# Inverting the row sums of attention: VectorE's reciprocal, or a logarithm and an exponential on ScalarE with a refinement on VectorE

### What is the reference?

```python
scores = einsum('btqhd,btkhd->bthqk', qh, kh) / sqrt(dh) + key_bias
attn = softmax(scores, axis=-1)              # exp(scores - max) / row sum
out = einsum('bthqk,btkhd->btqhd', attn, vh).reshape(B, T, L, c)
out = out @ w_out.T + b_out
x = x + out                                  # x -> _gn(x) ahead of both layers
x = x + sweeps(_gn(x))                       # down, up, right, left
```

### Which lines change?

For the first twelve queries, ScalarE takes the logarithm of the row sums `S` and the exponential of its negative, which gives a first inverse `r`, behind the exponentials of slot 11. VectorE then makes `-S r` (in place, in PSUM) and `O r` in slot 12, and `(2 - S r)(O r)` in slot 13, in place of two reciprocals of half the columns each and one product. The last query keeps its reciprocals.

```diff
-INVERT_AT, DIVIDE_AT, ... = (11, 12), 13, ...
+LOGARITHM_AT, INVERT_AT, DIVIDE_AT, ... = 11, 12, 13, ...
 # ScalarE, slot s, behind the exponentials, g, hi parts
+                p = query_at(s, LOGARITHM_AT)
+                if p is not None and not last_query(p):
+                    act.wait_ge(s_d, PRODUCTS0[p + 1])
+                    at_least(act, s_rf, 2 * p)
+                    nc.scalar.activation(recip[:, :], ps_o[p % 2][:, L:2 * L], ACT.Ln).then_inc(s_lg, 1)
+                    act.wait_ge(s_lg, p + 1)
+                    nc.scalar.activation(recip[:, :], recip[:, :], ACT.Exp, scale=-1.0).then_inc(s_rg, 1)
 # VectorE, slot s, behind the row maxima
-                for half in range(2):
-                    p = query_at(s, INVERT_AT[half])
-                    if p is not None and not last_query(p):
-                        lo = L // 2 * half
-                        if half == 0:
-                            dve.wait_ge(s_d, PRODUCTS0[p + 1])
-                            at_least(dve, s_n, p)
-                        vec.reciprocal(recip[:, lo:lo + L // 2], ps_o[p % 2][:, L + lo:L + lo + L // 2]
-                                       ).then_inc(s_rc, 1)
+                p = query_at(s, INVERT_AT)
+                if p is not None and not last_query(p):
+                    dve.wait_ge(s_rg, p + 1)
+                    at_least(dve, s_op, p - 1)
+                    vec.scalar_tensor_tensor(ps_o[p % 2][:, L:2 * L], ps_o[p % 2][:, L:2 * L], -1.0, recip[:, :],
+                                             ALU.mult, ALU.mult).then_inc(s_rf, 1)
+                    vec.tensor_tensor(attn[:, p % 2, :], ps_o[p % 2][:, 0:L], recip[:, :], ALU.mult).then_inc(s_rf, 1)
 ...
                 p = query_at(s, DIVIDE_AT)
                 if p is not None and not last_query(p):
-                    dve.wait_ge(s_rc, 2 * p + 2)
-                    at_least(dve, s_op, p - 1)
-                    vec.tensor_tensor(attn[:, p % 2, :], ps_o[p % 2][:, 0:L], recip[:, :], ALU.mult).then_inc(s_n, 1)
+                    dve.wait_ge(s_rf, 2 * p + 2)
+                    vec.scalar_tensor_tensor(attn[:, p % 2, :], ps_o[p % 2][:, L:2 * L], 2.0, attn[:, p % 2, :],
+                                             ALU.add, ALU.mult).then_inc(s_n, 1)
```

More of the change, by code:

```diff
@@ L155 @@
 TABLE_OF = [1 + t for j in range(N) for t, images in enumerate(TABLES) if images.start <= j < images.stop]
-INVERT_AT, DIVIDE_AT, PROJECT_AT, Y_AT, Y_STATISTICS_AT = (11, 12), 13, 15, 16, 17
+LOGARITHM_AT, INVERT_AT, DIVIDE_AT, PROJECT_AT, Y_AT, Y_STATISTICS_AT = 11, 12, 13, 15, 16, 17
 UNIT_SLOT = -7
@@ L428, in build @@
         s_rc = sem("row_sums_inverted")
+        s_lg = sem("logarithms_of_row_sums_made")
+        s_rg = sem("first_inverses_made")
+        s_rf = sem("refinements_made")
         s_n = sem("attention_divided")
@@ L1006, in _ @@
             dve.wait_ge(s_d, PRODUCTS0[p + 1])
-            dve.wait_ge(s_n, p)
+            dve.wait_ge(s_rf, 2 * p)
             dve.wait_ge(s_op, p - 1)
@@ L1011, in _ @@
                 vec.reciprocal(recip[:, part], ps_o[p % 2][:, L + part.start:L + part.stop]).then_inc(s_rc, 1)
-                dve.wait_ge(s_rc, 2 * p + half + 1)
+                dve.wait_ge(s_rc, half + 1)
                 vec.tensor_tensor(attn[:, p % 2, part], ps_o[p % 2][:, part], recip[:, part], ALU.mult).then_inc(s_n, 1)
```

### Where does the old version spend its time?

One profiled execution on the slowest core, in us unless ns is written; L12 is line 12 of the kernel. 1 busy time (PEld: TensorE's weight loads), 2 busy tenths in 40 slices (PEclk: granted clock), 3 DMA queues, 4 the chain that ended last, 5 costly groups with the idle time before them and its releaser, 6 DMA issues.

```text
span 399.1 us, 12678 instructions; the slowest of 8 cores (398.8 to 399.5 us)
## 1 busy us (share of the span) xinstructions
PE 384.7 (96%) x5296; PEld 310.6 (78%) x5296; DVE 311.3 (78%) x856; ACT 157.4 (39%) x344; POOL 193.6 (49%) x181
## 2 busy tenths in 40 slices
PE   8989999999999999999998799999999899999997
PEld 3556767667677767676665469999999899999996
DVE  3999888899898789989899966666666666666664
ACT  1887667657666765764566671000000000000000
POOL 8920459969999997896940001221111010123432
PEclk9999999999999999999999998888888888888887
DMA  7437775652352143221000050000000000001111
GB/s 194 137 105 154 198 198 156 152 135 55 80 134 68 41 106 84 67 67 40 2 2 3 1 179 4 2 3 3 2 3 3 2 4 2 3 4 44 45 46 45
DMA packets 14527, 25.70 MB, mean 64 GB/s; under 512 B 1746, under 2 KB 10754, under 8 KB 14342
## 3 DMA queue, kind: packets, MB, share of 16 engines
q1 hardware_dynamic: 14406, 24.88, 22.8%
q0 software_dynamic: 64, 0.02, 0.0%
HBM read 14.82 MB, written 8.00 MB: 57 GB/s over the span
## 4 chain that ended last, share of the span: by engine, by line
PE 83%; DVE 11%; ACT 2%; issue 2%; DMA 1%; SPq 0%; DVEq 0%
PE ps_t L1346 14%; PE ps_o L1346 14%; PE ps_m L1346 13%; PE ps_o L1260 10%; PE ps_m L1129 7%; PE ps_m L1118 6%; PE ps_t L1129 5%; DVE row_max L908 4%; PE ps_t L1118 4%; PE ps_o L1156 3%; PE ps_k L1194 2%; PE ps_o L1282 1%; DMA x_all<-x_dram 1%; ACT probs L811 1%; PE ps_k L1298 1%
## 5 line engine op out<-in xcount | busy, mean ns | idle before, releaser
L908 DVE TENSOR_REDUCE row_max<-ps_m 128x1 f32<-128x512 f32 (+1 forms) x133 | 81.1, 637 | 11.1 <-PE ps_m L1118 10.5
L572 POOL TENSOR_TENSOR sums<-sums,probs 128x1024 f32<-128x1024 f32 x36 | 85.7, 2381 | 5.4 <-ACT probs L811 0.5
L811 ACT ACTIVATE probs<-ps_m 128x512 f32<-128x512 f32 x116 | 66.8, 600 | 38.0 <-PE ps_m L1129 37.6
L710 POOL COPY state<-before 128x104 f32<-128x104 f32 x44 | 12.1, 274 | 132.1 <-DVE before L1073 132.1
L572 POOL TENSOR_TENSOR sums<-probs 128x1024 f32<-128x1024 f32 x22 | 52.3, 2379 | 20.0 <-ACT probs L811 20.0
L1346 PE MATMUL ps_o<-before,w_pairs 128*64 128x91 f32 x960 | 55.3, 266 | 0.0
L811 ACT ACTIVATE probs<-ps_t 128x512 f32<-128x512 f32 x76 | 45.2, 600 | 20.3 <-PE ps_t L1129 20.2
L908 DVE TENSOR_REDUCE row_max<-ps_t 128x1 f32<-128x512 f32 (+1 forms) x75 | 47.6, 637 | 6.1 <-PE ps_t L1118 5.9
L1260 PE MATMUL ps_o<-probs,v 128*32 128x256 f32 x768 | 51.8, 385 | 0.2 <-DVE y_all L1000 0.2
L1118 PE MATMUL ps_m<-kstack,qstack 96*128 96x512 f32 (+1 forms) x133 | 51.5, 400 | 0.4 <-DVE row_max L908 0.3
L1129 PE MATMUL ps_m<-qstack,kstack 98*128 98x256 f32 x232 | 51.5, 309 | 0.1
(11 more groups left out here) (153 smaller groups left out, 573.1 us busy)
## 6 DMA issues: line engine op xcount, KB each, us to landing
parts_of_k_and_q<-parts SPq DMA_DIRECT2D x24, 256.0 KB, 4.2
kstack<-parts_of_k_and_q SPq DMA_DIRECT2D x13, 256.0 KB, 3.4
qstack<-parts_of_k_and_q SPq DMA_DIRECT2D x11, 256.0 KB, 3.9
x_all<-x_dram SPq DMA_DIRECT2D x4, 512.0 KB, 8.0
w_later<-sweep_dram SPq DMA_DIRECT2D x1, 1728.0 KB, 7.7
kstack<-parts_of_k_and_q SPq DMA_DIRECT2D x13, 128.0 KB, 3.4
kstack<-parts SPq DMA_DIRECT2D x12, 128.0 KB, 3.6
qstack<-parts_of_k_and_q SPq DMA_DIRECT2D x11, 128.0 KB, 3.2
```

Source lines behind the costliest of these rows:

```text
L572: engine.tensor_tensor(sums[:, place, :], first, probs[:, tile % P_RING, :], ALU.add).then_inc(s_add[adder], 1)
L710: nc.gpsimd.tensor_copy(evens(line(d, place(d, j + 1))), by_position(before[:, k % 2, 0, :])).then_inc(s_kept, 1)
L811: nc.scalar.activation(probs[:, n % P_RING, 512 * half:512 * half + 512], bank_of(SCORES_BANK[2 * n + half])[:, :], ACT.Exp, scale=SCALE). ...
L908: vec.tensor_reduce(row_max[:, p % 2, w, half:half + 1], bank_of(ROWS_BANK[m])[:, 0:n * L], AX.X, ALU.max).then_inc(s_mr, 1)
```

### What were the times without the change?

| | before |
|---|---|
| time, median of 2 runs | 401.5 us (401.11 to 401.89) |
| the profiled execution's own time / its span | 401.44 us / 399.1 us |
| PE (TensorE matmul) busy | 384.7 us, 96% |
| DVE (VectorE) busy | 311.3 us, 78% |
| POOL (GpSimd) busy | 193.6 us, 49% |
| ACT (ScalarE) busy | 157.4 us, 39% |

### What did the forecast say?

The prediction took TensorE to bound attention, except near its end, where VectorE is nearly full. Its terms: 401.5 - 0.45 (middle) - 0.7 (end) + 0.3 (ScalarE's pair) = 400.65 us; predicted 400.7 us, range 398.8 to 402.4 us.

### What happened to the run time?

About level: a run takes 0.38% less time than it did.

| | before | after |
|---|---|---|
| time, median | 401.54 us (15 runs) | 400.31 us (16 runs) |
| ratio after / before, 95% interval | | 0.9962 [0.995, 0.9973] |
| profiled execution's own time / its span | 401.44 / 399.1 us | 399.88 / 398.1 us |
| sweeps begin (first product of the sweeps on TensorE) | 234.55 us | 232.53 us |

The change makes the kernel faster by 0.38%, about 1.5 us: clear of noise, within 2%. Medians are over all executions, while the ratios, from which such differences are worked out, leave out those in which the cores of one die ran longer than the other's at a lower granted clock. Both pages are of a core with a granted clock of 0.924 over its span.

What follows compares the result with a forecast made beforehand.

Steps and rivals of the forecast that it cites:

- TensorE sets the pace in the middle: Mid-attention, TensorE is busy 20.00 of 20 us, so nearly all of VectorE's 11.4 us relief lies off the path.
- VectorE saves 0.95 us per query: VectorE, twelve queries: loses 2.31 us of reciprocals and product, gains 1.36 us of new steps, 0.95 us less per query.
- priced at 0.475 us: VectorE's two new three-operand steps: 0.475 us each, taken from the y_all row.
- priced at roughly 0.9 us: ScalarE's logarithm and exponential of 256 columns: about 0.38 us each plus waits between, roughly 0.9 us per query.
- VectorE read the inverse in the next slot: VectorE reads the inverse a slot later, behind two row maxima, so that chain does not lengthen.
- The middle gives 0.45 us: Nine middle queries: shorter waits of TensorE's weight loads for row maxima, an estimated 0.05 us each, 0.45 us gained.
- The end gives 0.7 us: Near attention's end, VectorE nearly full: three queries could give 0.95 us each; a quarter counted, 0.7 us gained.
- ScalarE's pair costs 0.3 us: ScalarE's pair delays slot 12's exponentials, which free the ps_t bank TensorE takes again: 0.3 us charged in all.
- The margin of 1.18 us: Exponential ending at 107.96 frees the ps_t bank TensorE takes at 109.14: margin shrinks from 1.18 to some 0.3 us.
- The feared case: Slot 12's late exponentials stall TensorE 0.2 us or more in each of twelve queries, VectorE's relief yields nothing: 403.9 us.

Runs made afterwards that it cites:

- ScalarE's part alone: Kernel before plus an unused logarithm and exponential of 256 columns on ScalarE in slot 11 of twelve queries, awaited by slot 13's division: 403.45 us, ratio 1.0041.
- value copy first: Full change with ScalarE's logarithm and exponential moved from slot 11 to the head of slot 12, behind the value copy out of ps_k: 399.05 us, ratio 0.9934.

### Why the predicted time came close, and two of its terms were wrong

**The main cause.** The kernel got faster because VectorE works 1.05 us less in each of queries 9, 10 and 11, where it paces the end of attention. With the change in these three queries alone the kernel took 399.93 us against 401.63 us of before; with it in queries 0 to 8 alone, 402.41 us. With one unused reciprocal of 0.95 us put back per query, everything else as in the change, it took 402.47 us: the length of VectorE's work counts, and freeing its slot 11 alone gains nothing. ScalarE's new pair gives some of the gain back: without it, the first inverse left out, the kernel took 398.86 us.

The place can be read from the chains of waits. A chain is the work that ended last, followed back from the end. Before, VectorE carried it for 5 us ahead of query 9's output projection on TensorE (start, duration):

```profile
190.62 0.50 DVE row_max L908
191.12 0.10 issue
191.22 0.69 DVE row_max L908
...
192.19 0.87 DVE recip L986
193.05 1.14 DVE row_max L908 x2
194.19 0.55 DVE recip L986
194.73 0.23 issue
194.97 0.64 DVE row_max L908
195.61 0.04 issue
195.65 0.50 PE ps_t L1129 x2
```

After, TensorE carries the chain in the same stretch and goes straight on:

```profile
190.56 0.24 PE ps_m L1139 x2
190.80 0.23 PE ps_m L1128
191.03 0.24 PE ps_t L1139 x2
...
192.08 1.00 PE ps_o L1270 x16
...
193.50 0.43 PE ps_m L1139 x2
...
195.69 1.00 PE ps_o L1270 x16
```

With the full change, the time from query 8's output projection to query 9's fell by 1.09 us, and from there to query 10's and to query 11's by 0.72 and 0.61 us. Not all of the 1.09 us is relief in query 9: query 8's projection came 0.39 us late, and with the change in queries 0 to 8 alone that lag was gone by query 9 too, with no relief in query 9. Before, VectorE carries the chain from 182.62 to 188.13 us too, behind query 8's division; relieved of query 8's reciprocals it no longer does, which fits the lag's being made up. With the change in queries 9 to 11 alone the fall was 0.69 us. VectorE's pace does not end with the change: after it, VectorE still carries the chain from 201.35 to 209.94 us, with row maxima and the additions of exponentials that it makes for the last two queries.

**TensorE sets the pace in the middle, so most of the 11 us of relief is off the path: right.** In the kernel without ScalarE's pair, 9.5 us of relief (9 x 1.05) brought query 8's output projection 0.45 us forward, 0.58 us counted from query 0's.

**VectorE saves 0.95 us per query: close.** It saves 1.05 us. The three-operand steps were priced at 0.475 us from the step that adds the bias and x; they took 0.424 and 0.415 us. ScalarE's pair, priced at roughly 0.9 us with the wait between, took 0.83 us (107.12 to 107.95 us), and VectorE read the inverse in the next slot without waiting for it, as predicted.

**The middle gives 0.45 us: right for VectorE's relief by itself.** The way was the predicted one: from 60 to 180 us TensorE's weight loads waited 8.5 us for row maxima without the pair, and 10.5 us before. The size was an allowance that no row gave, so that it fits is in part luck. In the full change it did not show, since ScalarE's pair outweighed it there: query 8's projection came 0.39 us later.

**The end gives 0.7 us, a quarter of three times 0.95 us: this is the step that failed most.** From query 8's projection to the sweeps it gave 2.4 us in the full change and 2.2 us in the kernel with the change in these three queries alone, 70% or more of three times 1.05 us. Before, TensorE was idle for 1.28 us of 200 to 220 us and VectorE busy for 19.12 us; that row invites the reading "TensorE lacks little, so little can be won". Busy shares don't show who paces: from 180 to 200 us TensorE was busy 19.40 of 20 us before, yet the chain, which the prediction did not draw on there, spends 5 us in a row on VectorE.

**ScalarE's pair costs 0.3 us through the banks that slot 12's exponentials free: wrong in size and in mechanism.** It costs 0.84 us up to query 8 (whose projection came 0.39 us later than before with the pair and 0.45 us earlier without it) and about as much by the sweeps' start (0.90 us). It does so through the copy of the values out of PSUM, right behind it in ScalarE's queue, which ends 0.77 us later; TensorE's transposition of the row maxima writes into the bank that the copy reads and waits for it. The prediction named that copy and left out who waits for it. With the pair moved behind that copy, and the exponentials as late as before the move, the kernel took 399.05 us, as good as 398.86 us without the pair. The margin of 1.18 us at the exponentials' bank, which the prediction saw shrink to 0.3 us, shrank to 0.52 us (the exponential ends at 108.71 us, TensorE takes the bank at 109.23 us); from 60 to 180 us no product of scores waited for an exponential.

**The sum.** Predicted -0.45 - 0.7 + 0.3 = -0.85 us. By the starts of the projections and of the sweeps it was -0.45 - 2.5 + 0.9 = -2.0 us, of which about 1.5 us are left by the clock. So the gain was too small by 1.8 us and the cost by 0.6 us, and the sweeps took 0.5 us longer, which nobody predicted. That these misses offset each other in part is luck; that the forecast of 400.7 us met 400.31 us within 0.4 us is more because all of them are small against 400 us. The feared case, 403.9 us from a stall of 0.2 us in each query, did not come: the stall is there, on another wait, at under 0.1 us per query (0.84 us over nine).

ScalarE's activation table needed no change: the traces before and after have one table load each, of 1,283 ns at the start of the kernel, which already took logarithms beside its exponentials. The Trainium skill ("ScalarE: Activation LUTs", section "Step-by-step: what each stage is for") gives about 2.7 us for a load, the drain included, when the set of a function isn't active. The trace agrees that none was added, and its load took 1.28 us by itself.

### What carries over to other kernels?

Before pricing the relief of an engine that is not the busiest, read the chain of waits in each stage and not the busy shares: 1.05 us of relief per query was worth about 0.06 us in each of nine queries and 0.7 to 0.8 us in each of the last three. When work is put into an engine's queue, list what stands behind it and who waits for each item; here a copy of 0.38 us right behind it mattered and the exponentials behind that did not. Moving the new pair past that one copy took the time from 400.31 us to 399.05 us (ratios to before of 0.9962 and 0.9934).

### What did the runs show of the hardware?

- A three-operand step of VectorE with an immediate took 415 to 424 ns for 256 columns with one PSUM operand, the same as a plain product (416 ns). With a per-partition operand in its place (the step that adds bias and x) it took 476 ns in the mean of twelve. The Trainium skill ("VectorE: DVE Perf Modes", section "The TRN2 errata — SBUF-src ops pay a fixed extra latency per instruction") has (N + 151) / 0.96 ns for an fp32 add of two tensors; worked out for 256 columns that is an estimate of 424 ns, and the trace agrees within 9 ns for these steps, which have one operand in PSUM.
- A reciprocal of 128 columns took 948 to 954 ns where a product of 128 columns took 292 ns: 656 ns more, 5.1 ns per column. If the fixed part of both is the same, a reciprocal takes 5.1 ns on top of a product's 0.97 ns ((416 - 292) / 128), 6.1 ns per column. The Trainium skill ("VectorE: DVE Perf Modes", section "First, the fixed hardware budget") says that a reciprocal is an iterative divide with a repeat count of 8. Read as eight cycles per column, at the 0.96 GHz that the Trainium skill gives on that page (section "Specifications"), this would be an estimate of 8.3 ns per column; the measurement is lower, so that reading does not hold here.
- On ScalarE the logarithm out of PSUM took 385 ns and out of SBUF 414 ns, both for 256 columns.
- The sweeps, whose code no kernel changed, take 159.0 to 159.1 us before (from the first of their 60 steps to the last, by a sum that VectorE makes in each), 159.1 to 159.3 us in three of the other kernels, and 159.5 to 159.7 us in the change, with the change in queries 0 to 8 only, with ScalarE's part alone and with the value copy first. This holds, in one execution of each kernel, on each of cores 0, 3, 4, 6 and 7 whose granted clock was 0.92, so it is not chance in a single core. Most of it is one step of 60 that took 0.35 us longer, with no wait that the semaphores explain. After the change the two rows are the same instruction in the step before and in that step:

```profile
321.84 0.27 DVE L1090 TENSOR_TENSOR odd_conv<-ps_o,odd_rest 128x104 f32<-128x104 f32 x1 [0.23 <-PE ps_o L1356]
...
324.87 0.27 DVE L1090 TENSOR_TENSOR odd_conv<-ps_o,odd_rest 128x104 f32<-128x104 f32 x1 [0.58 <-PE ps_o L1356]
```

  With the value copy first it is the same step, on core 0 as on core 3; with the change in queries 0 to 8 only and with ScalarE's part alone it is an earlier one, near 290 us; before, there is none. So about 0.5 us of the difference between 2.0 us by the sweeps' start and 1.5 us by the clock lies in the sweeps. What causes the longer step was not tried and stays open.
